# Summing the two halves of a PSUM bank in one VectorE reduction, in the last four layers of a graph network

**Profiler page.** One profiled execution on the slowest core, in us unless ns is written; L12 is line 12 of the kernel. 1 busy time (PEld: TensorE's weight loads), 2 busy tenths in 40 slices (PEclk: granted clock), 3 DMA queues, 4 the chain that ended last, 5 costly groups with the idle time before them and its releaser, 6 DMA issues.

```text
span 2306.9 us, 42370 instructions
## 1 busy us (share of the span) xinstructions
PE 2256.2 (98%) x13827; PEld 1989.8 (86%) x13827; DVE 1705.6 (74%) x3397; ACT 867.1 (38%) x1147; POOL 373.4 (16%) x336
## 2 busy tenths in 40 slices
PE   8999999999999999999999999999999999989998
PEld 6899998999988888888888888878887888878887
DVE  6887878888876666666676666577777777778887
ACT  5444447777720000000013444444444444443332
POOL 5000002434300000000001222112221121212222
PEclk9999999999999999999999999999999999999999
DMA  3444443554310000001103444445553555536663
GB/s 136 143 150 147 156 152 116 167 177 162 119 44 19 19 10 19 10 19 33 45 0 134 167 158 162 149 148 175 171 168 134 171 167 172 166 128 206 205 206 120
DMA packets 55564, 285.36 MB, mean 124 GB/s; under 512 B 6432, under 2 KB 13120, under 8 KB 55360
## 3 DMA queue, kind: packets, MB, share of 16 engines
q1 hardware_dynamic: 49088, 278.62, 36.7%
q10 hardware_dynamic: 6400, 5.90, 0.8%
HBM read 281.08 MB, written 3.41 MB: 123 GB/s over the span
## 4 chain that ended last, share of the span: by engine, by line
PE 91%; DVE 3%; issue 1%; ACT 1%; DMA 0%; POOL 0%; ACTq 0%; POOLq 0%; DVEq 0%
PE bank L1315 30%; PE bank L1347 26%; PE bank L1354 20%; PE bank L1342 7%; PE bank L1343 7%; PE bank L1398 1%; DVE H L996 1%; DVE LO L874 1%; PE bank L1601 0%; DMA SHIFT<-in_be 0%; PE bank L1374 0%; POOL RSTD L495 0%; ACT H L621 0%; DVE RAW L866 0%; ACTq L637 0%
## 5 line engine op out<-in xcount | busy, mean ns | idle before, releaser
L1347 PE MATMUL bank<-H,HI 128*128 128x512 f32 x2704 | 676.1, 399 | 17.2 <-DVE H L996 12.1
L1347 PEld LDWEIGHTS bank<-H,HI 128*128 128x128 f32 x2704 | 496.5, 189 | 127.1 <-issue 16.6
L1354 PE MATMUL bank<-H,LO 128*128 128x256 f32 (+1 forms) x4056 | 545.8, 285 | 0.8 <-DVE LO L874 0.8
L1354 PEld LDWEIGHTS bank<-H,LO 128*128 128x128 f32 x4056 | 514.8, 189 | 14.4 <-DVE LO L874 1.5
L1315 PE MATMUL bank<-EHI,H 128*128 128x512 f32 x1664 | 521.7, 394 | 0.3 <-DVE ELO L1166 0.3
L495 POOL TENSOR_TENSOR RSTD<-VE,HALF 128x1 f32 (+1 forms) x130 | 236.6, 1820 | 1735.9 <-DVE VE L920 1735.9
L1176 DVE SCALAR_TENSOR_TENSOR ACC<-bank,NODE,ACC 128x256 f32<-128x256 f32 x806 | 352.2, 479 | 179.8 <-PE bank L1315 165.1
L1315 PEld LDWEIGHTS bank<-EHI,H 128*128 128x128 f32 x1664 | 312.6, 188 | 74.5 <-DVE ACC L1176 0.6
L527 ACT ACTIVATE HI<-RAW 128x1664 fp32r<-128x1664 f32 x156 | 248.5, 1594 | 256.8 <-PE bank L1347 167.2
L1342 PE MATMUL bank<-H,HI 128*128 128x258 f32 (+1 forms) x1326 | 327.3, 287 | 1.8 <-DVE H L1046 1.3
L1315 PE MATMUL bank<-ELO,H 128*128 128x512 f32 x832 | 327.6, 394 | 0.0
(11 more groups left out here) (171 smaller groups left out, 2161.1 us busy)
## 6 DMA issues: line engine op xcount, KB each, us to landing
RAW<-in_adjb SPq DMA_DIRECT2D x156, 832.0 KB, 4.5
RAWX<-in_adjb SPq DMA_DIRECT2D x52, 832.0 KB, 4.5
RAWY<-in_adjb SPq DMA_DIRECT2D x52, 832.0 KB, 4.6
RAWZ<-in_adjb SPq DMA_DIRECT2D x52, 832.0 KB, 4.5
EW<-in_e_w SPq DMA_DIRECT2D x16, 512.0 KB, 3.5
out<-X ACTq DMA_DIRECT2D x26, 128.0 KB, 2.2
X<-in_x SPq DMA_DIRECT2D x1, 2560.0 KB, 11.3
WONE<-in_w ACTq DMA_DIRECT2D x3, 256.0 KB, 4.7
```

The source lines that it names most:

```text
L1347: mm = nc.tensor.matmul(pacc[s][:, :], lhs, both, start=begin, stop=end and j == HB - 1)
L1354: mm = nc.tensor.matmul(pacc[s][:, 0:w], LO[:, q, j * P:(j + 1) * P], H[:, q * HB + j, 0:w], start=False, stop=False, skip_group_check=True)
```

**Starting point.**

| What | Value |
|---|---|
| Median of 3 runs | 2309.32 us |
| Profiled execution, own time | 2308.76 us |
| Its span in the profile | 2306.9 us |
| Granted TensorE clock, mean | 0.992 |
| PE (TensorE matmul) busy | 2256.2 us, 98% |
| DVE (VectorE) busy | 1705.6 us, 74% |
| ACT (ScalarE) busy | 867.1 us, 38% |
| POOL (GpSimd) busy | 373.4 us, 16% |

**Reference program.**

```python
# LAYER2
node = h @ W1
x2 = einsum('nk,nkf->nf', node, einsum('nc,kcf->nkf', h, W2))
x = x + relu(adj @ x2 + node @ b)
# LAYER3A, 3B, 3C, with A = adj * dinv[:, None] * dinv[None, :], dinv = sum(adj, -1) ** -0.5
h1 = h @ W1 + b1
n1 = layernorm(relu(A @ h1) + h1, g1, be1)
h2 = n1 @ W2 + b2
n2 = layernorm(relu(A @ h2) + n1, g2, be2)
h3 = n2 @ W3 + b3
x = x + layernorm(relu(A @ h3) + n2, g3, be3)
```

**Modification.** In the last four passes the ScalarE copy to CROSS (`cross`) is taken out, and the addition on VectorE becomes one `tensor_reduce` over both halves of the bank, which waits for the tile's last matmul itself (`lo_used`).

```diff
-            def cross(p, k):
-
-                if p <= LAYER1:
-                    return
-                n = T * p + k.t
-                act.wait_ge(lo_used, PRIME + 2 * (n + 1))
-                act.wait_ge(sum_ready, n)
-                nc.scalar.activation(CROSS[:, :], cross_of(k.s), ACT.Copy).then_inc(cross_ready, 1)
...
-                    if old:
-                        cross(p, k.prev())
                     if new:
                         hi(p, k.next(), 0)
...
                     cut_some(after, 0, HB - 3)
-                cross(p, LAST)
                 if after:
                     cut_some(after, HB - 3, HB)
...
                 else:
-                    dve.wait_ge(cross_ready, past(p, AFTER) + t + 1)
-                    nc.vector.tensor_tensor(SUM[:, :], main_of(k.s), CROSS[:, :], ALU.add).then_inc(sum_ready, 1)
+                    dve.wait_ge(lo_used, PRIME + 2 * (n + 1))
+                    nc.vector.tensor_reduce(SUM[:, :], pacc[k.s][:, :].rearrange("p (h f) -> p f h", h=2), AX.X,
+                                            ALU.add).then_inc(sum_ready, 1)
                     dve.wait_ge(sum_ready, n + 1)
```

More of the change, by code:

```diff
@@ L234, in build @@
         sq_ready, th_ready = sem("sq_ready"), sem("th_ready")
-        cross_ready, sum_ready, sum2_ready, y_ready = (
-            sem("cross_ready"), sem("sum_ready"), sem("sum2_ready"), sem("y_ready"))
+        sum_ready, sum2_ready, y_ready = (
+            sem("sum_ready"), sem("sum2_ready"), sem("y_ready"))
         deg_kept, deg1_kept, rdeg_kept, cnt_kept = sem("deg_kept"), sem("deg1_kept"), sem("rdeg_kept"), sem("cnt_kept")
@@ L285, in main_of @@
             return pacc[s][:, 0:F]
-        def cross_of(s):
-            return pacc[s][:, F:2 * F]
         def hi_of(j):
```

**Forecast.** The prediction took the TensorE-VectorE loop through HTLO and the dense product to set the pace in LAYER3B and nearly in LAYER3A. Terms 6.7, 5.7, 0.8 and -0.1 us made together +13 us: 2321 us, range 2312 to 2328 us.

**Outcome.** About level: a run takes 0.5% more time than it did.

The changed kernel takes 2320.55 us (median of 5 runs, 2319.88 to 2322.10) against 2309.64 us before; the ratio is 1.005, with a 95% interval of 1.0035 to 1.0065. It is slower by 10.9 us, and 2321 us was forecast.

A forecast was written before the change was run, and what follows sets the result against it.

The forecast's parts named there:

- the copy on ScalarE costs nothing in the loop: LAYER3B: the copy to CROSS starts 0.82 us ahead of the bias addition, so taking it away gives nothing there.
- the reduction at 0.69 us: VectorE, last four passes: the reduction reads 512 values in place of 256, 0.27 us more than the addition.
- 0.04 us of slack: LAYER3A: VectorE's wait for the dense product has a mean of 1.20 us, leaving about 0.04 us a tile.
- The terms of 6.7 and 5.7 us: Loop cost: LAYER3B 25 x 0.27 = 6.7 us, LAYER3A 25 x 0.23 = 5.7 us.
- the three hand-overs between passes: The last tile's longer sum in each hand-over, where VectorE works without a pause: 0.8 us in all.
- LAYER2 and LAYER3C nothing: These two passes have slack of more than 0.27 us a tile, so the longer sum adds nothing.
- the end -0.1 us: At the very end the copy (0.37 us and a hand-over) goes and 0.27 us comes: -0.1 us.
- The way to a faster kernel that it named: Reduction no longer than the addition, or better-falling loop instructions, plus hand-over gains: about 2305 us; faster by over 0.2%: 0.08.

**Why the prediction was right.**

The main cause: in the two passes LAYER3A and LAYER3B the work of VectorE and TensorE forms a closed loop. The last step of a round on VectorE, HTLO (the low part of the turned row), releases TensorE's dense product; the end of that product releases VectorE's bias addition, and the next tile's sum, norm, LO halves and HTLO stand behind it. The reduction made VectorE's part of the loop 0.264 us longer (686 ns in place of 422). 22 rounds (a round is one tile) of LAYER3A grew by 0.24 us each and 22 of LAYER3B by 0.27 us, 11.2 of the 11.7 us by which the profiled span grew. With the reduction read over 256 columns alone in these two passes (419 ns) the kernel took 2308.75 us, with the reduction only in the two other passes 2307.59 us, against 2308.35 us before: the length of this one instruction, at this place, is the whole loss.

Point by point:

- The forecast said that the copy on ScalarE costs nothing in the loop, since it starts 0.82 us ahead of the bias addition, behind which the sum stands. So it was: without the copy, and with the reduction over 256 columns, the time was that of before.
- It put the reduction at 0.69 us, from 1.04 ns an element and about 155 ns besides, taking 512 elements read and not 256 written. It measured 686 ns. The Trainium skill, VectorE: DVE Perf Modes, section The perf-mode tier table, has `tensor_reduce` at 1x for every type and memory, its lowest rate, as it has the fp32 `tensor_tensor`. This trace agrees: the reduction took 264 ns longer than the addition, 1.03 ns for each of the 256 elements more, and between 256 and 1664 elements a `tensor_tensor` of the kernel before takes 1.04 ns an element.
- It said that LAYER3B already ran at the pace of the loop and LAYER3A had 0.04 us of slack. Rounds became 0.27 and 0.24 us longer (10.16 to 10.43 us and 10.05 to 10.29 us): the full length, and the length less 0.02 us of slack.
- It counted 25 rounds in each. Between the 25 bias additions that follow one another in a pass lie 24 rounds, and the two last of these did not grow (9.93 and 10.02 us before, 9.94 and 10.02 us after in LAYER3A), so 22 rounds count. The terms of 6.7 and 5.7 us came out as 6.0 and 5.2 us.
- It gave the three hand-overs between passes 0.8 us in all, one longer sum each. They measured 0.60 + 0.46 + 0.27 = 1.3 us: in the hand-over to LAYER3A the last sum of LAYER2 and the first sum of LAYER3A each moved what follows by some 0.3 us. That is 0.5 us more than forecast, against 1.2 us too much for the rounds. Another 0.7 us in the other direction were there ahead of the first changed instruction.
- It gave LAYER2 and LAYER3C nothing and the end -0.1 us. TensorE's rows moved by 0 within both passes, and the end of the span by -0.1 us.
- The way to a faster kernel that it named, ScalarE no longer stopping for the copy at the hand-overs, did not come. At the last sum of LAYER2, VectorE works from 1497 to 1513 us without a pause, and ScalarE without the copy only waits longer for it (1.37 us in place of 0.84). That VectorE works without a pause in the whole hand-over, as the forecast had it, isn't so: behind that stretch it waits 0.64, 2.69 and 1.49 us for ScalarE, but for other work than the copy.
- The terms add up to 13.1 us, which would have given 2322.4 us from 2309.32 us; 2321 us was forecast. The profiled span grew by 11.7 us; the medians differ by 10.9 us, or by 12.2 us when the kernel before is taken from later runs (2308.35 us). The mechanism and the size of each term were right to about 0.7 us. That 2321 us came within 0.5 us of the measured median is partly luck: errors of both signs cancel in it, and the median of the kernel before moves by over a microsecond between sets of runs.

The loop, and not VectorE's load or its reading of PSUM, is what two runs with another order showed. With the bias addition moved behind the next tile's sum, so that VectorE no longer stands still for the dense product between HTLO and the sum, the same reduction gave 10.02 us a round and 2306.54 us in all; the copy and the addition in that order gave the same round and 2304.10 us. The move also took a wait of 0.53 us for GpSimd out of the same chain, and the shares of these two waits were not told apart. A first attempt, HTLO ahead of the LO half, gave 2313.77 us with the reduction and 2304.65 us with the addition: it took one wait for TensorE out of VectorE's chain and put another in, between ROW (the row that TensorE is to turn) and HTLO (1.02 us), and TensorE waited 0.36 us for ROW. That in this order 0.26 us more were enough for the chain to set the pace again was not foreseen.

**What to carry to other kernels.**

Fusing a copy on an idle engine and an addition into one instruction of another engine was no gain here, since the second engine's chain returns to itself through the busiest one. In such a case price the instruction by the elements it reads, and set it against the slack of the loop, not against the engine's busy share (VectorE was at 74%). The slack is read from the wait inside the loop: here 1.20 us of waiting for the dense product in LAYER3A, against 1.16 us in LAYER3B, where the loop already set the pace. This loop could be opened with the reduction as long as it was, by moving work that nobody waits for soon (the bias addition) behind work that somebody does: 14.0 us came back. After a new order, look for the wait that the order itself has made.

**What the runs showed that was not expected.**

That the loop already set the pace of LAYER3B before the change was forecast, but not what it cost. The chain of waits named TensorE alone there; yet its rounds are 10.16 us, and 10.02 us with the later bias addition, which made the kernel before faster by 4.7 us (2308.84 to 2304.10 us).

GpSimd's one-column step RSTD (the factor by which the norm scales a row) takes very different times. In the kernel after, LAYER3B, it starts just behind an LO half and ends after it:

```profile
1857.54 1.90 DVE L859 TENSOR_TENSOR LO<-RAW,HI 128x1664 fp32r<-128x1664 f32 x1
1857.68 2.16 POOL L492 TENSOR_TENSOR RSTD<-VE,HALF 128x1 f32 x1 [8.40 <-DVE VE L906]
...
1859.97 0.41 DVE L924 TENSOR_SCALAR SUM<-Y,MV,RSTD 128x256 f32<-128x256 f32 x1 [0.53 <-POOL RSTD L492]
```

With the bias addition between the sums and the LO half, RSTD starts during that addition, is done in 0.54 us beside the LO half, and VectorE's wait of 0.53 us is gone. In LAYER3B its median is 2140 ns after the change and 540 ns with the later bias addition (2127 ns before the change). The Trainium skill, SBUF — State Buffer, section Who interferes with whom, says that a VectorE instruction with two inputs in SBUF contends with a GpSimd instruction that reads SBUF, and that the order of issue decides which of them blocks. This trace agrees for RSTD: it ends 0.40 us after the end of the LO half that began before it (1859.84 against 1859.44 us), and isn't held by the one that began after it. That the LO half is held in turn isn't shown: beside the RSTD that began first it took 1.88 us, as elsewhere. How much of the 14 us that the later bias addition brought belongs to this was not tried.
